# Second attention of a five-stage kernel: two heads share a bank in the exponent pass and in the narrow maxima, and a few work items change places

## The chip, the cores and the metric

The kernel runs on one core of one Trainium2 chip. The metric is device time in microseconds of one execution. The core has a matrix engine (PE, with its weight loads PEld), a vector engine (DVE), an activation engine (ACT), a general engine (POOL) and a queue engine that starts transfers (SP); they run on their own instruction streams and wait for each other through semaphores.

## The reference

Eight batches of 512 tokens with 128 features pass through attention (16 heads of 8 features), a mixture of 8 experts, a second attention, and a token-mixing layer, each with a layer norm and a residual. The change touches the second attention alone:

```python
def _L1_attn_ref(X, W_q, W_k, W_v, W_o):
    # D_MODEL 128, N_HEADS 16, N_GROUPS 4, D_K 8, HEADS_PER_GROUP 4
    Xr = rope(X)
    Q = (Xr @ W_q.T).reshape(b, s, N_HEADS, D_K).transpose(0, 2, 1, 3)
    K = (Xr @ W_k.T).reshape(b, s, N_GROUPS, D_K).transpose(0, 2, 1, 3)
    V = (Xr @ W_v.T).reshape(b, s, N_GROUPS, D_K).transpose(0, 2, 1, 3)
    Q = Q.reshape(b, N_GROUPS, HEADS_PER_GROUP, s, D_K)
    scores = jnp.einsum('bghsd,bgtd->bghst', Q, K) / jnp.sqrt(jnp.float32(D_K))
    mask = jnp.triu(jnp.ones((s, s), dtype=scores.dtype), k=1) * -1000000000.0
    attn = jax.nn.softmax(scores + mask, axis=-1)
    out = jnp.einsum('bghst,bgtd->bghsd', attn, V)
    ...
    return out @ W_o.T
```

It is causal, and the four heads of a group share their keys and values.

## The kernel before

`attention()` builds both attentions; the second has `causal=True` and is 8 batches long. Each engine runs a loop over steps b (one for each batch, with steps before and after for what leads and trails) and, within a step, over 16 **units** u = 0 to 15: group g = u // 4 of four heads and tile t = u % 4 of 128 keys. `run_steps` sets that loop; the order within it is written out by hand.

**Two passes.** For a softmax the row maxima are needed first. The *maxima pass* (lines `score`, L535, and `mask`, L545) multiplies a tile of 128 queries with all its allowed keys, one head for each matmul, into a bank; two banks form a pair (`PAIR_A`), there are two pairs, and DVE takes the maxima of a pair in one `TENSOR_REDUCE` (`maximum`, L698). At t = 0, 1, 2, 3 the heads are 512, 384, 256 and 128 keys wide. The maxima are negated, split into two bf16 parts (`split_max`), transposed by PE (item m0 to m3, one for each group), copied by DVE into `MT` (L757) and loaded by SP (L873) as extra rows of the query operand. The *exponent pass* (`score_t`, L505, and `mask_t`, L515) multiplies a tile of 128 keys with all later queries, with the maxima in those extra rows, into one of two single banks (`ONE_B[0]`, `ONE_B[1]`); ACT takes the exponent of each bank into `P` (L637), and `values` (L492) multiplies `P` with the values. A tile t is 512 − 128 t queries wide. The maxima pass runs 8 units ahead of the exponent pass (`LEAD`).

**One unit on PE** has two halves, of two heads each. In a half, j = 0 and 1: a maxima matmul of head j on rows 64 j of the array, an exponent matmul of head 1 − j on the other 64 rows, then two mask pieces for each of them, alternating, each of 64 columns. Between the halves stand the `values` of the unit before. Before a maxima matmul, PE waits until DVE has taken the pair's earlier maxima (`a_free`); before an exponent matmul, until ACT has read that bank (`p_ready`).

**Items.** Further work of a step goes through one more bank, `PM`, one item after another; each waits until the one before has been read out of it. `CAUSAL_MISC` says after which unit an item runs on PE (a number with .5: after the first half of the next unit): projections xT, q, k and v for later batches, m0 to m3, oT0 to oT3 (a group's output, transposed; DVE then divides it with `RECIPROCAL` L734 and a multiplication L737), xoT and out. ACT or DVE reads an item out in the unit after it. In `vector.unit` the readout of an item at a whole number stands at i = 0 and 1 of the next unit, around the reduce of i = 1; that of a half number at i = 2 and 3, around the reduce of i = 3.

**Beside it** DVE and POOL finish the expert layer for a later batch in steps 0 to 4: DVE weighs (unit 7), combines (10), takes statistics (11), normalises `YM` (after unit 14) and adds (after 15). Steps 7 and 8 also carry the first stages of the token mixing.

## Time and profile before

| | us |
|---|---|
| median of 3 runs | 1147.43 |
| all runs | 1147.23, 1147.43, 1155.89 |
| the profiled execution | 1146.04 |
| its span, first to last instruction | 1144.2 |

Busy shares of the span: PE 85%, DVE 78%, ACT 61%, POOL 50%. Two attentions of equal size, the expert layer and the mixing layer follow each other; the second attention's exponent pass starts at 698.9 us and ends near 1075 us. A row of a timeline gives start, duration, engine, line, operation, output and input, and in brackets the idle time before it with what ended it. Matmuls are pipelined, so the distance between the starts of two matmuls says more than one's duration.

### The profile page before, as it was taken

The numbers are of one execution on the slowest core, as the hardware profiler recorded it, in microseconds if no ns is written. First come the engines' busy times: TensorE is split into PE (matmuls) and PEld (weight loads), VectorE is DVE, ScalarE is ACT, GpSimd is POOL, SyncE is SP. The second block draws the span as 40 slices with busy tenths as digits, with TensorE's granted clock in tenths as the row PEclk, the third lists the DMA queues.
The fourth block names the chain that finished last, engine by engine and source line by source line (L and its number), as shares of the span: only waits on it lengthen the run. The fifth ranks groups of instructions, "written<-read, shape, count | busy, mean of one in ns | idle before, by whom it ended". The sixth has DMA issues, their size and how long they took to land.

```text
span 1144.2 us, 23161 instructions
## 1 busy us (share of the span) xinstructions
PE 969.3 (85%) x8129; PEld 474.5 (41%) x8129; DVE 889.0 (78%) x1977; ACT 698.9 (61%) x1415; POOL 576.3 (50%) x711
## 2 busy tenths in 40 slices
PE   1799999989999998519999967988999989999773
PEld 0223323323232322218877753454544444554452
DVE  4879989898988897336789896787878787777486
ACT  1278887777767687307777633655656566666532
POOL 1424446675849272542143857676667755311144
PEclk9989999999999999859999985899989899999667
DMA  8355372726444413215786752231221312300001
GB/s 208 102 157 151 136 205 82 224 102 177 125 153 137 141 71 129 99 59 185 249 260 223 233 132 73 41 97 46 53 68 38 89 37 44 78 3 3 1 29 46
DMA packets 86940, 128.30 MB, mean 112 GB/s; under 512 B 12324, under 2 KB 59684, under 8 KB 85796
## 3 DMA queue, kind: packets, MB, share of 16 engines
q1 hardware_dynamic: 82728, 118.42, 35.0%
q0 software_dynamic: 4096, 8.40, 2.5%
q8 instruction: 65, 1.06, 0.4%
q14 instruction: 51, 0.42, 0.1%
HBM read 64.13 MB, written 62.13 MB: 110 GB/s over the span
## 4 chain that ended last, share of the span: by engine, by line
PE 37%; DVE 9%; POOL 4%; issue 3%; ACT 3%; DMA 0%; POOLq 0%; DVEq 0%; ACTq 0%; SPq 0%
PE PV L492 6%; PE PS L535 5%; PE PS L505 3%; PE PS L1197 3%; PE PS L1199 3%; PE PS L1198 3%; PE PS L515 2%; PE PM L455 2%; PE PM L438 2%; DVE MX L698 1%; ACT arena L637 1%; PE PS L545 1%; DVE stat L252 1%; PE PM L441 1%; PE PV L1208 1%
## 5 line engine op out<-in xcount | busy, mean ns | idle before, releaser
L698 DVE TENSOR_REDUCE MX<-PS 128x2 f32<-128x1024 f32 (+3 forms) x512 | 516.7, 1015 | 123.5 <-PE PS L545 67.2
L637 ACT ACTIVATE arena<-PS 128x512 f32<-128x512 f32 (+3 forms) x1024 | 478.4, 519 | 193.2 <-PE PS L515 107.3
L505 PE MATMUL PS<-ops 50*128 50x512 bf16 (+3 forms) x1024 | 318.0, 361 | 29.0 <-ACT arena L637 20.7
L535 PE MATMUL PS<-ops 48*128 48x512 bf16 (+3 forms) x1024 | 312.2, 368 | 32.9 <-DVE MX L698 16.5
L492 PE MATMUL PV<-arena,VO 128*32 128x512 f32 (+3 forms) x2048 | 245.0, 552 | 1.2 <-ACT arena L637 1.2
L535 PEld LDWEIGHTS PS<-ops 48*128 48x128 bf16 x1024 | 82.0, 96 | 249.1 <-issue 168.8
L273 POOL TENSOR_TENSOR ve<-mv,eps 128x4 f32<-128x4 f32 x56 | 15.0, 267 | 242.9 <-DVE mv L261 242.8
L505 PEld LDWEIGHTS PS<-ops 50*128 50x128 bf16 x1024 | 88.0, 94 | 112.3 <-ACT arena L637 77.3
L545 PE MATMUL PS<-W 64*128 64x64 bf16 x1024 | 111.4, 199 | 0.0
L515 PE MATMUL PS<-W 64*128 64x64 bf16 x1024 | 110.0, 196 | 0.0
L515 PEld LDWEIGHTS PS<-W 64*128 64x128 bf16 x1024 | 89.6, 100 | 18.5 <-issue 5.6
L1320 DVE TENSOR_TENSOR HL<-H,HH 128x512 fp32r<-128x512 f32 x92 | 72.3, 785 | 20.8 <-ACT HH L1264 19.1
L545 PEld LDWEIGHTS PS<-W 64*128 64x128 bf16 x1024 | 78.5, 100 | 12.4 <-issue 5.8
L1297 POOL TENSOR_TENSOR ZL<-ZF,ZH 128x512 fp32r<-128x512 f32 x23 | 30.2, 1315 | 87.2 <-ACT ZH L1278 79.3
L1073 POOL DMA_INDIRECT grouped_rows<-ZB,SLOT x64 | 63.1, 987 | 19.5 <-issue 18.0
L1260 ACT ACTIVATE H<-PS,PARAMS 128x512 f32<-128x512 f32 x92 | 60.9, 693 | 10.6 <-PE PS L1199 10.5
L276 POOL TENSOR_TENSOR rstd<-ve,minus_half 128x4 f32<-128x4 f32 x56 | 59.8, 1068 | 4.4
L492 PEld LDWEIGHTS PV<-arena,VO 128*32 128x32 f32 x2048 | 41.3, 110 | 47.5 <-issue 39.1
L404 POOL TENSOR_TENSOR SPL<-QS,zero 128x512 bf16<-128x512 f32 (+1 forms) x30 | 31.6, 1052 | 53.4 <-ACT QS L605 48.7
L1429 POOL DMA_INDIRECT YG<-grouped_rows,SLOT x48 | 46.9, 976 | 14.4 <-issue 13.0
L438 PE MATMUL PM<-XNT,W 128*128 128x512 f32 (+1 forms) x64 | 41.7, 738 | 11.3 <-DVE XO L737 9.7
L455 PE MATMUL PM<-W,OT 128*128 128x128 f32 x256 | 45.1, 302 | 3.4 <-ACT XR L614 1.6
(176 smaller groups left out, 1573.6 us busy)
## 6 DMA issues: line engine op xcount, KB each, us to landing
WB<-expert_weights SPq DMA_DIRECT2D x46, 512.0 KB, 5.0
grouped_rows<-RT SPq DMA_DIRECT2D x80, 256.0 KB, 2.8
ops<-scratch_q SPq DMA_DIRECT2D x64, 192.0 KB, 4.5
expert_weights<-WST SPq DMA_DIRECT2D x8, 1024.0 KB, 6.8
scratch_q<-SPL SPq DMA_DIRECT2D x16, 384.0 KB, 2.6
ops<-scratch_k SPq DMA_DIRECT2D x32, 192.0 KB, 4.2
ZTK<-grouped_rows SPq DMA_DIRECT2D x23, 256.0 KB, 4.4
grouped_rows<-YOUT SPq DMA_DIRECT2D x23, 256.0 KB, 4.5
```

What stands on the lines that cost most here:

```text
L438: m = pe.matmul(PM[0:n_out, :], w(wt), XNT[:, b % 2, :], start=True, stop=True)
L455: m = pe.transpose(PM[:, i * 128:(i + 1) * 128], OT[:, i * 128:(i + 1) * 128], ident)
L492: m = pe.matmul(PV[32 * j:32 * j + 32, q0(t):T], VO[:, b % 2, t, kv, :], P[:, u % 4, j, q0(t):T], start=(t == 0), stop=(t == NT - 1))
L505: return pe.matmul(ONE_B[j][:, q0(t):T], KO[r, b % 2, keys_at(h), t * 128:(t + 1) * 128], QO[r, b % 2, h // 2, q0(t):T], start=True, stop= ...
L515: return pe.matmul(ONE_B[j][:, first:first + TILE_ROWS], CAUSAL[r, 1, piece, :], CAUSAL[r, 0, piece, at:at + TILE_ROWS], start=False, stop ...
L535: return pe.matmul(PAIR_A[j // 2][:, at:at + keys(i)], QO[r, b % 2, h // 2, i * 128:(i + 1) * 128], KO[r, b % 2, keys_at(h), 0:keys(i)], s ...
L545: return pe.matmul(PAIR_A[j // 2][:, first:first + TILE_ROWS], CAUSAL[r, 2, piece, :], CAUSAL[r, 0, piece, at:at + TILE_ROWS], start=False ...
L637: nc.scalar.activation(P[:, u % 4, 2 * half + j, q0(t):T], ONE_B[j][:, q0(t):T], ACT.Exp).then_inc(S["p_ready"], 1)
L698: nc.vector.tensor_reduce(MX[:, b % 2, g, i, :].rearrange("p (r k) -> p r k", r=2)[:, :, j // 2], PAIR_A[j // 2].rearrange("p (r s) -> p r ...
L1073: pool.indirect_dma_start(RS, bass.IndirectOffsetOnAxis(ap=SLOT[:, n, k, i:i + 1], axis=0), ZB[:, n % 3, i, :], None).then_inc(r_scattered ...
L1260: nc.scalar.activation(H[:, k, :], hidden_bank(k), ACT.Gelu, bias=bias1(n, k)).then_inc(e_h, 1)
L1320: nc.vector.tensor_tensor(HL[:, n % 2, k, :], H[:, k, :], HH[:, n % 2, k, :].bitcast(F32), ALU.subtract).then_inc(e_hl, 1)
```

## The change

Lines of the kernel before end in the 500s to 700s; in the changed kernel the same functions stand some 20 to 50 lines lower: `score` L567, `score_t` L529, `mask` L582 and L585, `mask_t` L543, `values` L513, the reduce L751, `RL` L784, `XO` L787, q and k L459, v L462.

- A count of *turns* replaces the fixed two halves: a group has 6 turns instead of 8 halves. Tiles t = 0 and 1 keep two, tiles t = 2 and 3 (*narrow*) have one.
- Exponent pass: a matmul covers half of the queries (256, or what is left) of **two heads** that share the keys, up to 512 columns in one bank, where it covered all queries of one head. A mask piece covers the diagonal block of both heads (2 × 64 columns) and stands in the first turn only. ACT takes the exponent of the bank in one instruction with two pieces on either side: 12 for a group instead of 16.
- Maxima pass: in a narrow unit two heads lie beside each other in a bank, so all four heads fill one pair; one reduce with 4 results for each row replaces two with 2; a mask piece covers both heads. The pair alternates with the turn, not with the half.
- `a_free` counts turns; the waits in PE, ACT, DVE and SP use the new count. For the first attention the counts come out as before, and the order of its instructions on all engines is the same in both kernels.
- Items: v moves from unit 15 to 7, oT0, oT1 and oT2 from 6.5, 10.5 and 14.5 to 6, 10 and 14.

```diff
-               5: ("m2", "attend"), 6.5: ("oT0", "attend"), 8: ("xT", "project"), 9: ("m3", "attend"),
-               10.5: ("oT1", "attend"), 11: ("q", "project"), 12: ("k", "project"), 13: ("m0", "prepare"),
-               14.5: ("oT2", "attend"), 15: ("v", "prepare")}
+               5: ("m2", "attend"), 6: ("oT0", "attend"), 7: ("v", "prepare"), 8: ("xT", "project"),
+               9: ("m3", "attend"), 10: ("oT1", "attend"), 11: ("q", "project"), 12: ("k", "project"),
+               13: ("m0", "prepare"), 14: ("oT2", "attend")}
...
+            TURNS_BEFORE = (0, 2, 4, 5) if causal else (0, 2, 4, 6)
+            GROUP_TURNS = 6 if causal else 8
+            HALF = T // 2
+            def narrow(t):
+                return causal and t >= NT // 2
+            def turns_of(t):
+                return range(1 if narrow(t) else 2)
+            def turn(b, u, half=0):
+                g, t = divmod(u, NT)
+                return (b * NG + g) * GROUP_TURNS + TURNS_BEFORE[t] + half
+            def span(t, half):
+                first = q0(t) + half * HALF
+                return first, min(first + HALF, T)
...
                 def score_t(b, u, half, j):
                     if (b, u, half) != (0, 0, 0):
-                        pe.wait_ge(S["p_ready"], (b * UNITS + u) * HG + half * 2 - j)
-                    r = rows_of(h % 2, 0, ROWS)
-                    return pe.matmul(ONE_B[j][:, q0(t):T],
-                                     KO[r, b % 2, keys_at(h), t * 128:(t + 1) * 128], QO[r, b % 2, h // 2, q0(t):T],
-                                     start=True, stop=not causal)
+                        pe.wait_ge(S["p_ready"], 2 * turn(b, u, half) - j)
+                    r = rows_of(j, 0, ROWS)
+                    tile = slice(t * 128, (t + 1) * 128)
+                    if causal:
+                        first, last = span(t, half)
+                        return pe.matmul(ONE_B[j][:, 0:2 * (last - first)], KO[r, b % 2, g, tile],
+                                         QO[r, b % 2, g * HG // 2:(g + 1) * HG // 2, first:last],
+                                         start=True, stop=half == 1)
...
+                def mask_t(u, j, piece):
+                    first, last = span(t, 0)
+                    dst = ONE_B[j][:, 0:2 * (last - first)].rearrange("p (k n) -> p k n", k=2)
+                    return pe.matmul(dst[:, :, at:at + TILE_ROWS], CAUSAL[r, 1, piece, :],
+                                     CAUSAL[r, 0, piece, at:at + TILE_ROWS].unsqueeze(1).to_broadcast(
+                                         [TILE_ROWS, 2, TILE_ROWS]), start=False, stop=piece == 1)
...
+                    if j == 0 and n >= 2:
+                        pe.wait_ge(S["a_free"], n - 1)
+                    r = rows_of(j, 0, TERM_ROWS)
+                    bank = PAIR_A[n % 2][:, j * 512:(j + 1) * 512]
+                    for k in range(2) if narrow(t) else (half,):
+                        h = g * HG + 2 * k + j
+                        at = k * HALF if narrow(t) else 0
+                        m = pe.matmul(bank[:, at:at + keys(i)], QO[r, b % 2, h // 2, i * 128:(i + 1) * 128],
+                                      KO[r, b % 2, keys_at(h), 0:keys(i)], start=at == 0, stop=not causal)
...
-                    for half in range(2):
+                    for half in turns_of(u % NT):
                         for j in range(2):
                             if ahead:
-                                a = score(*ahead, 2 * half + j)
+                                a = score(*ahead, half, j)
                             if "attend" in st:
                                 t = score_t(b, u, half, 1 - j)
                             for piece in range(2 if causal else 0):
                                 if ahead:
-                                    a = mask(ahead[1], 2 * half + j, piece)
-                                if "attend" in st:
-                                    t = mask_t(u, half, 1 - j, piece)
+                                    a = mask(*ahead, half, j, piece)
+                                if "attend" in st and half == 0:
+                                    t = mask_t(u, 1 - j, piece)
...
+                    n = turn(b, u, half)
+                    v.wait_ge(S["a_full"], 2 * (n + 1))
+                    if narrow(t):
+                        src = PAIR_A[n % 2].rearrange("p (r k s) -> p r k s", r=2, k=2)[:, :, :, 0:keys(i)]
+                    else:
+                        mx, src = mx[:, :, half], PAIR_A[n % 2].rearrange("p (r s) -> p r s", r=2)[:, :, 0:keys(i)]
+                    nc.vector.tensor_reduce(mx, src, AX.X, ALU.max).then_inc(S["a_free"], 1)
```

Three places show how the order moves. First PE, the second half of a unit with t = 2 and the values before it in order; L535 and L545 are the maxima pass, L505 and L515 the exponent pass. Before, this stretch runs twice in such a unit, once on either side of the values:

```order
L535 MATMUL PS<-ops 128x256
L505 MATMUL PS<-ops 128x256
L545 MATMUL PS<-W 128x64
L515 MATMUL PS<-W 128x64
L545 MATMUL PS<-W 128x64
L515 MATMUL PS<-W 128x64
L492 MATMUL PV<-arena,VO 32x384 x4
```

In the changed kernel the same place, once in the unit (L567, L582 maxima; L529, L543 exponent):

```order
L567 MATMUL PS<-ops 128x256 x2
L529 MATMUL PS<-ops 128x512
L582 MATMUL PS<-W 128x2x64
L543 MATMUL PS<-W 128x2x64
L582 MATMUL PS<-W 128x2x64
L543 MATMUL PS<-W 128x2x64
L513 MATMUL PV<-arena,VO 32x384 x4
```

Two maxima matmuls on the same rows now stand ahead of the exponent matmul, and no second half follows the values.

Second PE, the end of a step before: unit 15's last half, the item v (L441), and unit 0 of the next step.

```order
L535 MATMUL PS<-ops 128x128
L505 MATMUL PS<-ops 128x128
L545 MATMUL PS<-W 128x64
L515 MATMUL PS<-W 128x64
L545 MATMUL PS<-W 128x64
L515 MATMUL PS<-W 128x64
L441 MATMUL PM<-W,XNT 128x32 x4
L535 MATMUL PS<-ops 128x512
```

In the changed kernel v (L462) stands at the end of unit 7, behind that unit's values, and ahead of unit 8:

```order
L582 MATMUL PS<-W 128x2x64
L543 MATMUL PS<-W 128x2x64
L582 MATMUL PS<-W 128x2x64
L543 MATMUL PS<-W 128x2x64
L513 MATMUL PV<-arena,VO 32x256 x4
L462 MATMUL PM<-W,XNT 128x32 x4
L567 MATMUL PS<-ops 128x512
```

Third DVE, units 14 and 15 of a step that normalises `YM`, up to the first reduce of the next step. Before:

```order
L757 COPY MT<-PM 8x512
L698 TENSOR_REDUCE MX<-PS 128x2 x2
L281 TENSOR_SCALAR YM<-YM,mv,rstd 128x128 x4
L698 TENSOR_REDUCE MX<-PS 128x2
L734 RECIPROCAL RL<-PM 128x16
L698 TENSOR_REDUCE MX<-PS 128x2
L737 TENSOR_TENSOR XO<-PM,RL 128x4x32
L1460 TENSOR_TENSOR X<-X,YM 128x512
L698 TENSOR_REDUCE MX<-PS 128x2
```

In the changed kernel:

```order
L807 COPY MT<-PM 8x512
L751 TENSOR_REDUCE MX<-PS 128x4
L281 TENSOR_SCALAR YM<-YM,mv,rstd 128x128 x4
L784 RECIPROCAL RL<-PM 128x16
L751 TENSOR_REDUCE MX<-PS 128x4
L787 TENSOR_TENSOR XO<-PM,RL 128x4x32
L1510 TENSOR_TENSOR X<-X,YM 128x512
L751 TENSOR_REDUCE MX<-PS 128x2
```

Two reduces of two results each have become one of four in each of the two units; `RL` now stands directly behind `YM`. What stands beside the reduces keeps its order.

## Rows read from the trace of the kernel before

**Rows 1.** Busy time by engine in steps 3, 5 and 6 (columns in the first line)
```profile
core 0: us, PE busy (x) PEld busy (x) DVE busy (x) ACT busy (x) POOL busy (x), PEclk, DMA share, GB/s
...
845.50:892.50 47.00, 43.17 (x575) 22.60 (x576) 38.00 (x87) 28.70 (x73) 32.76 (x37) 0.94 0.23 60
...
939.60:984.20 44.60, 42.00 (x575) 22.13 (x576) 33.49 (x71) 28.74 (x73) 23.07 (x27) 0.96 0.20 50
984.20:1026.30 42.10, 39.47 (x567) 21.25 (x568) 31.81 (x62) 27.28 (x70) 5.63 (x7) 1.00 0.17 32
```

**Rows 2.** Timeline, PE, first exponent matmuls of units 14, 2, 4, 6, 8, 10, 12
```profile
838.12 0.28 PE L505 MATMUL PS<-ops 50*128 50x256 bf16 x1
...
852.68 0.28 PE L505 MATMUL PS<-ops 50*128 50x256 bf16 x1
...
856.96 0.39 PE L505 MATMUL PS<-ops 50*128 50x512 bf16 x1
...
862.72 0.28 PE L505 MATMUL PS<-ops 50*128 50x256 bf16 x1
867.44 0.37 PE L505 MATMUL PS<-ops 50*128 50x512 bf16 x1 [0.15 <-ACT arena L637]
...
872.92 0.28 PE L505 MATMUL PS<-ops 50*128 50x256 bf16 x1
...
879.11 0.39 PE L505 MATMUL PS<-ops 50*128 50x512 bf16 x1
```

**Rows 3.** Timeline, PE and ACT, units 6 and 7 of step 6
```profile
1000.39 0.85 PE L492 MATMUL PV<-arena,VO 128*32 128x384 f32 x8
...
1001.18 0.28 PE L535 MATMUL PS<-ops 48*128 48x256 bf16 x1
...
1001.36 0.27 PE L505 MATMUL PS<-ops 50*128 50x256 bf16 x1
...
1001.59 0.66 ACT L637 ACTIVATE arena<-PS 128x256 f32<-128x256 f32 x2 [0.69 <-PE PS L515]
...
1001.78 0.23 PE L535 MATMUL PS<-ops 48*128 48x128 bf16 x1
...
1002.03 0.23 PE L505 MATMUL PS<-ops 50*128 50x128 bf16 x1
...
1002.52 0.64 PE L492 MATMUL PV<-arena,VO 128*32 128x256 f32 x8
...
1003.09 0.66 PE L455 MATMUL PM<-W,OT 128*128 128x128 f32 x4
```

**Rows 4.** Timeline, PE, two pairs of a unit with t = 0 at full clock
```profile
833.92 0.39 PE L535 MATMUL PS<-ops 48*128 48x512 bf16 x1
...
834.21 0.38 PE L505 MATMUL PS<-ops 50*128 50x512 bf16 x1
```

**Rows 5.** Timeline, DVE and PE, around the end of step 2
```profile
840.78 2.05 DVE L281 TENSOR_SCALAR YM<-YM,mv,rstd 128x128 f32<-128x128 f32 x4
...
843.54 0.27 DVE L737 TENSOR_TENSOR XO<-PM,RL 128x128 f32<-128x128 f32 x1
...
843.86 1.68 PE L441 MATMUL PM<-W,XNT 128*128 128x32 f32 x8 [1.40 <-DVE XO L737]
845.47 0.60 PE L535 MATMUL PS<-ops 48*128 48x512 bf16 x1
```

**Rows 6.** Timeline, PE, item q in step 3 and item v in step 6
```profile
878.05 1.12 PE L438 MATMUL PM<-XNT,W 128*128 128x512 f32 x2 [0.78 <-DVE XO L737]
...
1025.27 1.08 PE L441 MATMUL PM<-W,XNT 128*128 128x32 f32 x8 [0.78 <-DVE XO L737]
```

**Rows 7.** Groups by form, DVE, 830.5 to 878 us: count, busy, mean ns
```profile
L698 DVE TENSOR_REDUCE MX<-PS 128x2 f32<-128x1024 f32 x8 | 9.8, 1222 | 5.8 <-PE PS L545 5.8
...
L698 DVE TENSOR_REDUCE MX<-PS 128x2 f32<-128x512 f32 x8 | 5.4, 671 | 0.6 <-PE PS L545 0.5
```

**Rows 8.** DMA issues: a small transfer of SP, KB each, us to landing
```profile
PARAMS<-params_dram SPq DMA_DIRECT2D x15, 4.0 KB, 2.5
```

## What I predict, and why

> **What bounds it now.** I read first the busy times by step, since nothing ahead of the second attention changes. A step of 47.0 us has PE busy 43.2, DVE 38.0, ACT 28.7 and POOL 32.8 us [rows 1]: PE looks like the bound. Then I read the distances between unit starts, and they say otherwise. Units 2 and 3 take 4.28 us together, 6 and 7 4.72, 10 and 11 6.19, and units 14, 15, 0 and 1 14.56 [rows 2]; two units of the same matmul sizes differ by up to 1.9 us, so a good part is waiting.
>
> The timeline of units 6 and 7 shows what for. A pair (one maxima and one exponent matmul of 256 columns with their masks) takes 0.18 us, from 1001.18 to 1001.36; the next unit's exponent matmul starts at 1002.03 although its maxima matmul was there at 1001.78, because ACT starts on the first bank at 1001.59 and needs 0.66 for both [rows 3]. At small t the two banks go back and forth between PE and ACT four times a unit, each time for little work. A second wait stands at a step's end: PE idles 1.40 us until 843.86 for the division of oT2, which sits behind 2.05 us of `YM` on DVE, and only then runs v [rows 5]. Behind it the 512-column matmul's row is 0.60 us long, against 0.39 at full clock [rows 4, 5]: the granted clock has fallen to its lower level, 1.2 GHz. Over step 3 it is 0.94 of full [rows 1].
>
> **Prices on PE.** At full clock a pair of 512 + 128 mask columns takes 0.29 us and one of 256 + 128 takes 0.18 [rows 3, 4]. That is 0.43 ns a column plus 0.015 us a pair. Were the two members not side by side, 1280 columns would cost 0.55, so they overlap.
>
> A narrow turn has, for each j, two maxima matmuls on the same rows, then the exponent matmul on the others. Issued in order, the exponent matmul starts when the second maxima matmul does. At t = 2 that is 256 + 512 + 256 mask columns for each j, 0.46 us, 0.92 a turn; at t = 3 half the matmul columns, 0.29 and 0.58. With full overlap it would be 0.70 and 0.47. Before, the four pairs cost 0.72 (four of 0.18) and 0.50. I take the in-order prices, since nothing suggests that a matmul passes another. At t = 0 and 1 a pair of the first turn is 512 + 256 columns, 0.35; one of the second is 0.27 and 0.22. A group's four turns there cost 2.38 us against 2.12 before (pairs of 0.29 and 0.24), 0.26 more; most of it lies under the ACT and DVE work that sets those units, and I book 0.3 a step. Values cost 0.79 us for 384 columns and 0.57 for 256 [rows 3], so 1.01 for 512 and 0.35 for 128; oT and xoT 0.6 [rows 3]; v 1.0 and q 1.06 [rows 2, 6].
>
> **Prices on DVE and ACT.** A reduce of 1024 elements takes 1.22 us, of 512 0.67 [rows 7]; the fixed part is 0.12. Two reduces fewer a group save 0.25, 1 us a step, on an engine with 9 us of slack: nothing by itself. ACT has 12 exponents a group instead of 16; it isn't the bound, so I count no gain and no loss beyond the waits that go.
>
> **The sum for a step with expert work.**
> - Units 2 and 3: 0.92 + 0.79 + 0.58 + 0.57 + 0.6 (xoT) = 3.46 against 4.28: −0.8. ACT no longer holds PE: its two exponents start some 0.23 us after a bank is full (1001.36 to 1001.59 [rows 3]) and run under the 0.79 us of values.
> - Units 6 and 7: the same with oT0 in place of xoT, and then v, which waits for oT0's division. On DVE a reduce (0.67) and the multiplication (0.27 [rows 5]) stand between unit 7's turn and that; with 0.25 for the signal 1.2 us, of which 0.57 are covered by values: wait 0.65. Sum 3.46 + 0.65 + 1.0 = 5.1 against 4.72: +0.4. v's cover at unit 15 was none; here it has a new wait.
> - Units 10 and 11: 3.46 + 0.65 + 1.06 (q) = 5.2 against 6.19: −1.0.
> - Units 14 to 1, counted from unit 14. PE: turn 0.92, values 0.79, oT2 0.6: 2.3; unit 15: 0.58 + 0.57: 3.45; unit 0's first turn 0.7 and values 0.35: 4.5. Its second turn waits for unit 15's reduce. DVE: unit 14's reduce from 1.2 to 2.4, `YM` 2.05 to 4.4, RL 0.27 (as XO), the reduce 0.67: 5.3. So PE goes on at 5.35, turn 0.54, oT3 0.6: 6.5. Unit 1 needs the reduce of unit 0's first turn: XO 0.27, the addition to X 0.6 (512 elements, half a reduce of 1024), reduce 1.22 after 5.3: 7.3. Then 0.7, 1.01, 0.44 and m1 0.3 (512 columns, 0.22, and their loads): 9.8 against 14.56: −4.8. Of this about 2.4 is v and its wait.
> - Late next: the extra query rows. m1's copy into `MT` on DVE follows unit 1; with a reduce and statistics ahead of it, it ends some 1.5 us into unit 2. From there SP's two issues and the landing take about 3 us (2.5 for a transfer of that size [rows 8]), so 4.5 us after unit 2's start, where unit 4 starts after 3.5. I book +0.5, with something of DVE's lag in it; below nothing to above 1.0.
>
> −0.8 + 0.4 − 1.0 − 4.8 + 0.5 + 0.3 = −5.4 us. Five steps (0 to 4) have this: −27. Steps 5 and 6 have no `YM`: their last units lose the narrow waits (0.8), v (1.0) and its wait (0.78 [rows 6]), the others as above: −3.4 each, −7. Step 7 has no v and carries mixing: −2. In all −36 us. From the profiled execution's 1146.0 us this gives **1110 us**; the median of the runs is 1.4 us above that execution.
>
> The clock is kept as it is. Bounds: a granted share of 0.94 means 12% of a step at half rate, 2.8 us of PE work lost in each. If the waits that remain are too short to lower it, up to 2.8 us a step come back (−20 in all); if the new waits at units 1, 7 and 11 lower it as the one at 15 did, as much is lost.
>
> **A rule that speaks against it.** Until now the matmuls of both passes read and write runs of columns without a gap; the changed mask pieces write two runs of 64 and read one run twice, and no row shows such a matmul. Priced by the nearest row, a piece of 128 columns costs between one stream (0.055 us) and two (0.11). In issue order a group has four tiles with two such pieces for each j, 4 × 2 × 2 × 128 = 2048 columns; at twice the price 0.88 us more, 3.5 a step, 26 in all. I take one stream, since a run of 64 columns is as long as today's pieces, which run at column rate (a pair with four of them 0.18). The Trainium skill ("PSUM — Partial Sum Buffer", Specifications) says that any non-contiguous access pattern slows matmuls significantly, without a figure. By that rule the time would be near the rival's 1136 below; no row here shows it either way.
>
> **Rivals.**
> - *DVE comes back as the wait* (0.17). DVE keeps 37 of its 38 us and a step would last 41.6, so it would be busy 89% of the time. Where statistics or weighing stand ahead of a reduce (units 2, 5, 6, 7), PE waits for a pair as at unit 0. Four waits of 0.65 a step take 2.6: 18 in all, **1128**. For it: the 9 us of slack fall to 4. Against it: two pairs of banks still lie between them.
> - *More than I count* (0.12): narrow turns overlap fully (−0.33 a group, 1.3 a step) and the clock gets back half of its loss (1.4): **1090**.
> - *Two-piece masks cost double* (0.08): 1110 + 26 = **1136**.
> - *Slower: uneven pairs no longer overlap* (0.07). If a matmul with a gap, or one of other length, runs alone, a group streams all its columns one after another (5120, 4096, 3072 and 2048 at t = 0 to 3), 6.2 us, where I count 3.9 (2.38 + 0.92 + 0.58): 2.3 a group, 9.2 a step. Less the 5.4 won it is +3.8 a step, **1174**. It decides from 1.35 us a group, about 60% of the overlap lost. Against it: equal pairs overlap today [rows 3, 4]; whether unequal ones do no row shows.
> - *It doesn't do what it says* (0.06): the narrow units' waits move to the bank of the next turn of t = 0, still with ACT, and the clock falls more often: **1146**.
>
> **How the numbers follow.** The forecast has 0.50. 1% is 11.5 us, about what a measurement of this kernel can tell from no change, so faster means below 1134.6. The forecast, the DVE wait and the better case lie below (0.79), and half of the doubled masks, whose time stands at the limit: 0.83. The other half and no change: 0.10. Slower: 0.07. The range takes the better case and the DVE wait with the clock's bounds around the forecast: from 1088 to 1137; it leaves out the slower case, no change and the tails, about 0.2.
>
> **What would show it.** Right: units 2 and 3 near 3.5 us and units 14 to 1 near 10, v within 1.3 us of unit 7's last values, no PE wait for ACT in narrow units, steps 1 to 4 near 41.6 us, DVE at 37 us in each. Pairs: the distance from the first maxima matmul of a narrow turn to its values, 0.92 and 0.58. Wrong: mask rows with two pieces spaced like 256 columns; exponent matmuls starting only when the maxima matmuls end; a granted clock below 0.9 in steps 1 to 4; waits of the first exponent matmul of units 0 and 4 for the rows from `MT` of over 1 us.

## The result, and the profile after

The changed kernel takes **1110.57 us** (median of 4 runs, 1107.18 to 1114.05) against 1147.33 us before in the same session: ratio 0.967, interval 0.960 to 0.974. The forecast was 1110, in the range 1088 to 1137.

From here on the *stage* is the time from the first to the last exponent matmul of the second attention, and a *unit sum* is the distance between the first exponent matmuls of two units, as in [rows 2], here as the median of steps 1 to 4 (units 14 to 1: of the three step ends between them; the 14.56 of [rows 2] is one of these, their median before is 15.3).

| profiled execution, us | before | after |
|---|---|---|
| whole execution | 1146.04 | 1107.18 |
| stage begins / ends | 698.9 / 1075.4 | 692.0 / 1037.4 |
| stage | 376.5 | 345.4 |
| step 0 to 7 | 52.3 46.6 47.7 47.0 47.2 44.5 42.1 49.1 | 48.6 42.9 42.3 42.2 41.1 42.2 41.9 44.3 |

The two profiles differ by 38.9 us, and only 31.1 of them lie in the stage. The stage began 6.9 us earlier: 2.7 us of that had come by the end of the first attention and some 3.5 more in the expert layer, whose instructions are the same in both kernels. Over the fourteen traces of this study that beginning lies between 691.0 and 701.7 us: this is what one execution differs from the next. So the change itself won about 31 us in this pair of traces.

Steps 3 to 6 of the changed kernel, busy times by engine (columns as in [rows 1], which has steps 3, 5 and 6 of before):

```profile
core 0: us, PE busy (x) PEld busy (x) DVE busy (x) ACT busy (x) POOL busy (x), PEclk, DMA share, GB/s
...
825.80:868.00 42.20, 39.34 (x460) 20.61 (x460) 36.93 (x77) 26.41 (x57) 31.38 (x37) 0.96 0.28 66
868.00:909.10 41.10, 37.39 (x461) 19.88 (x462) 37.73 (x80) 26.45 (x57) 33.02 (x38) 1.00 0.28 68
909.10:951.30 42.20, 37.34 (x462) 19.93 (x464) 34.22 (x69) 26.44 (x57) 23.57 (x28) 1.00 0.23 54
951.30:993.10 41.80, 40.68 (x452) 20.99 (x452) 30.01 (x54) 25.36 (x54) 5.63 (x7) 0.84 0.17 35
```

In step 4 (the second of them) DVE is busy 37.73 of 41.10 us, PE 37.39: DVE is now as full as PE. The granted clock is 1.00 in steps 4 and 5 and 0.84 in step 6, which therefore won only 0.3 us.

The reduces of the narrow units, by form in step 4 (count, busy, mean ns):

```profile
L751 DVE TENSOR_REDUCE MX<-PS 128x4 f32<-128x1024 f32 x4 | 4.8, 1200 | 0.0
...
L751 DVE TENSOR_REDUCE MX<-PS 128x4 f32<-128x512 f32 x4 | 2.5, 633 | 0.0
```

They cost what their elements cost [rows 7], once instead of twice half.

Units 10 and 11 of step 4, timeline of PE; they have the turns of units 6 and 7, for which [rows 3] stands before:

```profile
894.07 0.28 PE L567 MATMUL PS<-ops 48*128 48x256 bf16 x1
894.13 0.39 PE L529 MATMUL PS<-ops 50*128 50x512 bf16 x1
894.19 0.27 PE L567 MATMUL PS<-ops 48*128 48x256 bf16 x1
894.30 0.22 PE L582 MATMUL PS<-W 64*128 64x128 bf16 x1
...
894.36 0.21 PE L582 MATMUL PS<-W 64*128 64x128 bf16 x1
...
894.89 0.85 PE L513 MATMUL PV<-arena,VO 128*32 128x384 f32 x8
...
896.26 0.23 PE L567 MATMUL PS<-ops 48*128 48x128 bf16 x1
...
896.82 0.64 PE L513 MATMUL PV<-arena,VO 128*32 128x256 f32 x8
897.87 1.13 PE L459 MATMUL PM<-XNT,W 128*128 128x512 f32 x2 [0.41 <-DVE XO L787]
```

A turn takes 0.82 us at t = 2 (894.07 to 894.89) and 0.56 at t = 3 (896.26 to 896.82). The exponent matmul starts at 894.13, before the second maxima matmul at 894.19. Mask pieces of two times 64 columns follow each other after 0.06 us. The last row is q.

The step end, the place of [rows 5], from step 4 to 5 (timeline of SP, DVE and PE):

```profile
905.03 1.58 SPq L893 DMA_DIRECT2D scratch_q<-SPL  x3
905.08 0.40 DVE L807 COPY MT<-PM 8x512 bf16<-8x512 bf16 x1
906.54 3.46 DVE L281 TENSOR_SCALAR YM<-YM,mv,rstd 128x128 f32<-128x128 f32 x4
906.58 0.28 PE L529 MATMUL PS<-ops 50*128 50x256 bf16 x1
906.65 1.28 SPq L923 DMA_DIRECT2D ops<-MT  x2
907.71 0.39 PE L567 MATMUL PS<-ops 48*128 48x512 bf16 x1
909.10 0.39 PE L529 MATMUL PS<-ops 50*128 50x512 bf16 x1 [1.01 <-DMA ops<-MT]
910.09 0.62 DVE L751 TENSOR_REDUCE MX<-PS 128x4 f32<-128x512 f32 x1
910.77 0.39 PE L567 MATMUL PS<-ops 48*128 48x512 bf16 x1 [0.53 <-DVE MX L751]
912.69 0.33 PE L567 MATMUL PS<-ops 48*128 48x384 bf16 x1 [0.65 <-DVE MX L751]
```

Three things are to be seen. `YM` takes 3.46 us, not 2.05 [rows 5]. Unit 0's first exponent matmul waits until 909.10 for the rows of m0: they lie in `MT` at 905.48, but SP is busy with q's transfer to `scratch_q` and issues their load only at 906.65. And unit 0's second turn (910.77) needs unit 15's reduce (910.09), which stands behind `YM`.

The waits of the whole stage in the changed kernel (total us, times, longest):

```profile
PE PS L529 <- DMA ops<-MT: 11.3, 9, 2.3
...
PE PS L529 <- ACT arena L684: 7.2, 8, 3.8
...
PE PS L567 <- DVE MX L751: 5.8, 8, 1.3
...
PE PM L462 <- DVE XO L787: 5.1, 7, 0.8
```

Before, PE waited 39 times for ACT here (14.9 us), 7 times for v's division (11.5), and never so long for a row from `MT` (0.8, by the weight loads alone). Of the nine waits for rows from `MT`, six are for m0's rows, at unit 0 of steps 1 to 6 (1.0 to 2.3 us each, 8.5 together). The others are for m1's rows at unit 4 (1.98 us in step 0, 0.48 in step 3) and 0.34 us in step 7.

### The profile page after: what moved, and what is told of

The parts are those of the page before. It is cut to its first block, busy times and chain, and to the rows that moved or that the text cites. A ratio compares the mean times of both kernels' runs of the same rounds, so it can differ in the third digit from the quotient of the medians.

```text
span 1105.4 us, 20665 instructions
## 1 busy us (share of the span) xinstructions
PE 932.2 (84%) x7233; PEld 455.0 (41%) x7233; DVE 884.7 (80%) x1913; ACT 680.5 (62%) x1287; POOL 574.4 (52%) x711
## 4 chain that ended last, share of the span: by engine, by line
PE 30%; DVE 14%; POOL 4%; issue 3%; ACT 2%; DMA 1%; SPq 0%; POOLq 0%; DVEq 0%; ACTq 0%
PE PV L513 4%; DVE MX L751 4%; PE PS L567 4%; PE PS L1247 3%; PE PS L1249 3%; PE PS L1248 3%; PE PS L529 2%; DVE stat L252 2%; PE PM L459 1%; DVE YM L281 1%; PE PM L501 1%; PE PV L1258 1%; DVE HL L1370 1%; PE PV L1288 1%; ACT arena L684 1%
## 5 line engine op out<-in xcount | busy, mean ns | idle before, releaser
L751 DVE TENSOR_REDUCE MX<-PS 128x2 f32<-128x1024 f32 (+2 forms) x448 | 506.2, 1137 | 102.2 <-PE PS L567 48.5
L684 ACT ACTIVATE arena<-PS 128x512 f32<-128x512 f32 (+1 forms) x896 | 460.1, 568 | 178.4 <-PE PS L543 82.1
L567 PE MATMUL PS<-ops 48*128 48x512 bf16 (+3 forms) x1024 | 293.7, 364 | 35.5 <-DVE MX L751 18.8
L513 PE MATMUL PV<-arena,VO 128*32 128x512 f32 (+3 forms) x2048 | 243.5, 549 | 1.2 <-ACT arena L684 1.2
L533 PE MATMUL PS<-ops 50*128 50x512 bf16 x512 | 169.9, 393 | 13.8 <-DMA ops<-MT 7.4
L567 PEld LDWEIGHTS PS<-ops 48*128 48x128 bf16 x1024 | 72.4, 96 | 236.9 <-issue 156.3
L529 PE MATMUL PS<-ops 50*128 50x512 bf16 (+1 forms) x384 | 122.9, 368 | 18.8 <-DMA ops<-MT 11.3
L1123 POOL DMA_INDIRECT grouped_rows<-ZB,SLOT x64 | 63.1, 987 | 19.5 <-issue 18.0
L533 PEld LDWEIGHTS PS<-ops 50*128 50x128 bf16 x512 | 40.2, 93 | 66.5 <-ACT arena L684 50.9
L543 PE MATMUL PS<-W 64*128 64x128 bf16 x512 | 65.9, 224 | 0.0
L513 PEld LDWEIGHTS PV<-arena,VO 128*32 128x32 f32 x2048 | 40.9, 109 | 49.8 <-issue 37.3
L425 POOL TENSOR_TENSOR SPL<-QS,zero 128x512 bf16<-128x512 f32 (+1 forms) x30 | 31.5, 1051 | 48.2 <-ACT QS L646 43.6
L585 PE MATMUL PS<-W 64*128 64x64 bf16 x512 | 55.4, 200 | 0.0
L529 PEld LDWEIGHTS PS<-ops 50*128 50x128 bf16 x384 | 35.3, 95 | 40.7 <-ACT arena L684 21.0
L459 PE MATMUL PM<-XNT,W 128*128 128x512 f32 (+1 forms) x64 | 40.9, 725 | 9.0 <-DVE XO L787 7.4
L585 PEld LDWEIGHTS PS<-W 64*128 64x128 bf16 x512 | 43.6, 102 | 10.1 <-issue 3.9
```

Source lines behind the costliest of these rows:

```text
L513: m = pe.matmul(PV[32 * j:32 * j + 32, q0(t):T], VO[:, b % 2, t, kv, :], P[:, u % 4, j, q0(t):T], start=(t == 0), stop=(t == NT - 1))
L529: return pe.matmul(ONE_B[j][:, 0:2 * (last - first)], KO[r, b % 2, g, tile], QO[r, b % 2, g * HG // 2:(g + 1) * HG // 2, first:last], star ...
L533: return pe.matmul(ONE_B[j][:, :], KO[r, b % 2, keys_at(h), tile], QO[r, b % 2, h // 2, :], start=True, stop=True)
L543: return pe.matmul(dst[:, :, at:at + TILE_ROWS], CAUSAL[r, 1, piece, :], CAUSAL[r, 0, piece, at:at + TILE_ROWS].unsqueeze(1).to_broadcast( ...
L567: m = pe.matmul(bank[:, at:at + keys(i)], QO[r, b % 2, h // 2, i * 128:(i + 1) * 128], KO[r, b % 2, keys_at(h), 0:keys(i)], start=at == 0, ...
L585: return pe.matmul(bank[:, first:first + TILE_ROWS], CAUSAL[r, 2, piece, :], eye, start=False, stop=piece == 1)
```

## The experiments

Each kernel was profiled and timed beside the kernel before; the stage and the unit sums are those of its one profiled execution. The medians of kernels with like unit sums (the change, single masks, exponent first) lie up to 6 us apart and their stages up to 3.6 us from the changed kernel's, so the unit sums decide more than the totals. The three rows with a short `YM` leave work out, so their times are no times of a usable kernel.

| us | time | ratio [interval] | stage | units 2+3 | 6+7 | 10+11 | 14 to 1 |
|---|---|---|---|---|---|---|---|
| before | 1147.3 | 1 | 376.5 | 4.28 | 4.72 | 6.19 | 15.3 |
| items alone | 1125.2 | 0.980 [0.972, 0.989] | 357.0 | 4.28 | 4.75 | 5.10 | 13.3 |
| pairs alone | 1117.8 | 0.973 [0.966, 0.980] | 358.3 | 3.69 | 3.69 | 5.07 | 15.3 |
| items, exponent pairs | 1112.9 | 0.968 [0.961, 0.976] | 353.4 | 3.90 | 4.80 | 4.96 | 14.2 |
| items, narrow maxima | 1108.8 | 0.968 [0.960, 0.976] | 348.1 | 4.09 | 5.01 | 4.87 | 10.9 |
| the change | 1110.6 | 0.967 [0.960, 0.974] | 345.4 | 3.66 | 5.12 | 4.81 | 11.0 |
| single masks | 1104.5 | 0.966 [0.958, 0.974] | 342.6 | 3.62 | 5.13 | 4.83 | 11.2 |
| exponent first | 1105.4 | 0.963 [0.956, 0.970] | 349.0 | 3.81 | 5.12 | 4.81 | 12.6 |
| m0 first | 1106.3 | 0.964 [0.957, 0.972] | 340.1 | 3.61 | 5.12 | 4.81 | 11.05 |
| short `YM` | 1107.5 | 0.964 [0.958, 0.971] | 349.6 | 3.71 | 5.12 | 4.95 | 11.6 |
| items, short `YM` | 1106.2 | 0.965 [0.960, 0.970] | 343.1 | 4.28 | 4.75 | 5.10 | 10.4 |
| m0 first, short `YM` | 1094.3 | 0.955 [0.950, 0.960] | 327.7 | 3.72 | 5.13 | 5.25 | 8.95 |
| m0 first, `YM` spread | 1099.4 | 0.956 [0.952, 0.960] | 338.2 | 3.73 | 5.12 | 4.81 | 10.1 |
| the same without pairs | 1103.7 | 0.962 [0.958, 0.965] | 339.5 | 4.07 | 4.75 | 5.10 | 10.1 |

### The change in its parts

**Items alone**: the kernel before with the new table of items.

```diff
-  14.5: ("oT2", "attend"), 15: ("v", "prepare")}
+  7: ("v", "prepare"), ... 14: ("oT2", "attend")}
```

> The kernel before with the changed places of v, oT0, oT1 and oT2 and nothing else. Theory (the two parts add up): v and its wait leave unit 15 (2.4 us a step), q's wait at unit 11 shrinks (0.8), v at unit 7 costs 1.0 and some wait (0.3): 1.9 us a step, 13 in all, ratio to before near 0.989; units 2 and 3 stay at 4.3 us together. Rival (the gain is the items', since the clock falls behind the wait at unit 15): 4 us a step, 28 in all, ratio near 0.976.

**Pairs alone**: the changed kernel with the old table, the same lines turned round.

> The changed kernel with the items at their places of before. Theory: the narrow units keep their gain (units 2 and 3 at 3.5 us), v stands behind YM again: 23 us of 36 remain, ratio to before near 0.980. Rival (the gain is the items'): ratio near 0.993. Rival (DVE's lag at a step's end eats what the narrow units win, as it has less time): ratio 1.0.

**Exponent pairs** with the new items, maxima by halves as before:

```diff
-                    for k in range(2) if narrow(t) else (half,):
+                    for k in (half,):
```

> The changed kernel with the maxima pass as before: two turns of two heads in narrow units, two reduces. Theory (the exchange between PE and ACT is what narrow units waited for): nearly all of the gain stays, 0 to 8 us given back (1 us of DVE a step, one more wait for a pair), ratio to before 0.967 to 0.975. Rival (the narrow maxima matter as much, since PE waits for a pair to be read): half is given back, ratio near 0.984.

**Narrow maxima** with the new items, one head for each exponent matmul as before:

```diff
-                        return pe.matmul(ONE_B[j][:, 0:2 * (last - first)], KO[r, b % 2, g, tile],
+                    return pe.matmul(ONE_B[j][:, q0(t):T], KO[r, b % 2, keys_at(h), tile],
```

> The changed kernel with the exponent pass as before: one head for each matmul and bank, 16 exponents a group; narrow maxima and items as changed. Theory: the exchange with ACT stays, so the time is that of the items alone within 4 us, ratio near 0.987; units 2 and 3 at 4.1 us or more. Rival (maxima matter as much): ratio near 0.978.

Items and pairs each give more than half of the 31 us (19.5 and 18.2 of the stage); together they don't add up. Over the items, the exponent pairs win 3.6 us, the narrow maxima 8.9, both 11.6. The items alone came out nearer their rival (0.976) than their theory (0.989), the pairs alone better than their theory (0.980). The exponent pairs' total lies inside their theory's range, but their stage keeps only 23.1 of the 31.1 us. That the narrow maxima alone would bring almost the whole gain was expected neither by their theory nor by their rival, and it doesn't fit an ACT that holds PE in the narrow units. The gain is at the step end: 10.9 us where items alone have 13.3 and exponent pairs 14.2. There the items alone show this (timeline, PE and DVE, step 2 to 3):

```profile
837.48 3.10 DVE L281 TENSOR_SCALAR YM<-YM,mv,rstd 128x128 f32<-128x128 f32 x4
...
840.66 0.36 DVE L698 TENSOR_REDUCE MX<-PS 128x2 f32<-128x256 f32 x1
...
841.17 0.37 PE L535 MATMUL PS<-ops 48*128 48x512 bf16 x1 [2.56 <-DVE MX L698]
```

Unit 0's *first* maxima matmul waits 2.56 us. With two halves in a narrow unit it needs the pair that unit 15's first half filled, whose reduce (840.66) is behind `YM`. With one pair for a narrow unit it needs unit 14's, reduced ahead of `YM`; only the second turn needs unit 15's. By the waits, PE lost 16.3 us in 9 waits for a reduce with items alone, 17.4 in 9 with exponent pairs, 4.7 in 7 with narrow maxima, 5.8 in 8 with the change. The pairs alone leave v at unit 15, where it waits for the division behind `YM` (18.2 us in 7 waits, 3.4 the longest); that is why they win in units 2 to 11 and nothing at the end.

**Items alone with a short `YM`**, to test that reading: the lump is taken away rather than passed.

```diff
-  normalise(v, ROUTE, ..., c_rstd, (n + 1) * 2, c_ln)
+  normalise_tile(v, ROUTE, ..., c_ln, NT - 1)      # n >= 3
```

> The kernel before with the new item places (as in the run with the items alone), and of the four YM tiles that DVE normalises behind unit 14 in steps 0 to 4 only the last is done; the output differs. Question: why do the narrow maxima alone give nearly all of the change at a step's end? Theory A: because with one pair of banks for each narrow unit PE runs through units 14 and 15 without a reduce that stands behind YM on DVE. Then taking YM away does the same for the old two-halves units: unit 15 falls from 4.00 us (items alone) to 2.3 to 2.7, units 14 to 1 from 13.31 to 11.0 to 11.8, the exponent stage from 357.0 to 348 to 351 us, the time to about 1117. Theory B: the narrow maxima gain through fewer matmuls, masks and reduces and the shorter YM does nothing here either (as beside the changed kernel): unit 15 stays over 3.5, the stage over 355 us.

The first theory holds, by more than it said: units 14 to 1 take 10.4 us, the stage 343.1, without a single pair of heads. This run also takes work from DVE; that the place of the work is enough, with all of it done (and m0's load moved too), the last run below shows. The same place:

```profile
823.78 0.34 DVE L281 TENSOR_SCALAR YM<-YM,mv,rstd 128x128 f32<-128x128 f32 x1
...
824.20 0.36 DVE L698 TENSOR_REDUCE MX<-PS 128x2 f32<-128x256 f32 x1
...
824.71 0.37 PE L535 MATMUL PS<-ops 48*128 48x512 bf16 x1 [0.15 <-DVE MX L698]
```

### The prices of a narrow turn

**Single masks**: each two-piece mask as two of 64 columns without a gap.

```diff
-  pe.matmul(dst[:, :, at:at + TILE_ROWS], ..., eye.to_broadcast([TILE_ROWS, 2, TILE_ROWS]), ...)
+  for k in range(2):
+      pe.matmul(dst[:, k, at:at + TILE_ROWS], ..., eye, ...)
```

> The changed kernel with each two-piece mask matmul issued as two of 64 columns, one run each. Theory (a two-piece mask streams at column rate): the same columns, so the changed kernel's time within 3 us, or up to 6 more for the additional instructions. Rival (a piece with a gap costs double, the Trainium skill's rule on access patterns in "PSUM — Partial Sum Buffer"): up to 26 us less than the changed kernel.

**Exponent first**: in narrow turns the exponent matmul is issued ahead of the two maxima matmuls.

```diff
+  swap = causal and narrow(u % NT)
-  if ahead:
+  if ahead and not swap:
       a = score(*ahead, half, j)
   t = score_t(b, u, half, 1 - j)
+  if ahead and swap: a = score(*ahead, half, j)
```

> The changed kernel with the exponent matmul ahead of the two maxima matmuls in narrow turns. Theory of the prediction (issue order holds the exponent matmul back): a narrow turn falls from 0.92 to 0.70 us and from 0.58 to 0.47, 1.3 us a step, 9 us less than the changed kernel. Rival (on other rows it starts at once anyway, as the changed kernel's timeline has it 0.06 us behind the first maxima matmul): no change, within 3 us.

Neither changes the sums of units 6 and 7 or 10 and 11 by more than 0.02 us (5.13 and 4.83; 5.12 and 4.81): a mask piece with a gap costs its columns once, and what is issued first on the other rows hardly matters (a turn at t = 2 takes 0.77 us instead of 0.82, and the unit sums keep nothing of it). The doubling in the first rival is the bound that the prediction set, not a figure of the page. The totals are 6 and 5 us below the changed kernel's, by the ratios 0.966 and 0.963 against 0.967 with intervals that overlap: no difference is shown.

### The step end of the changed kernel

**m0 first**: SP issues the load of m0's rows ahead of q's transfers.

```diff
-  if u == (12 if b != OPENING_STEP and not causal else 14) and "project" in st:
+  if u == (15 if causal and b != OPENING_STEP else ...) and "project" in st:
       to_scratch(b, 0)
```

> The changed kernel with SP's transfers of q to scratch behind the load of m0's rows instead of ahead of it. Theory (in steps 0 to 4 DVE sets unit 0's second turn, m0's rows only its first): unit 15 falls from 2.5 us to about 1.3 but unit 0 grows by as much; steps 5 and 6, where the rows come last, win 2 us each: 1 to 5 us less than the changed kernel. Rival (m0's rows set the end of every step): 1.2 us in each of five steps and 2.3 in two, 11 us less.

The rows' wait goes, and the other limit takes its place (timeline, SP, DVE and PE, step 2 to 3):

```profile
823.28 1.25 SPq L923 DMA_DIRECT2D ops<-MT  x2
...
824.31 3.46 DVE L281 TENSOR_SCALAR YM<-YM,mv,rstd 128x128 f32<-128x128 f32 x4
...
825.73 0.39 PE L529 MATMUL PS<-ops 50*128 50x512 bf16 x1
...
827.86 0.62 DVE L751 TENSOR_REDUCE MX<-PS 128x4 f32<-128x512 f32 x1
...
828.54 0.39 PE L567 MATMUL PS<-ops 48*128 48x512 bf16 x1 [1.68 <-DVE MX L751]
```

Units 14 to 1 stay at 11.05. Where there is no `YM` (step 5 to 6) they fall from 13.5 to 9.0, and step 6 from 41.9 to 37.6 us (1.65 of that is the clock in its units 8 and 9, of which more below).

**Short `YM`** beside the changed kernel, the same edit as above:

> The changed kernel with three of the four tiles of YM's normalisation left out in steps 0 to 4 (so these rows are not normalised). Theory (YM, 3.46 us on DVE in the changed kernel, holds unit 15's reduce and with it unit 0's second turn): units 14 to 1 take about 1 us less in steps 0 to 4, until m0's rows hold them: 3 to 7 us less than the changed kernel. Rival (m0's rows alone set it): no change.

At first this looked like no gain: the median is 11.6. Step by step the end takes 10.1, 10.1, 13.4, 11.6, 11.6 us (after: 12.6, 11.0, 12.9, 11.0, 11.0). The rows of m0 still come late, and the long ones run at the lower clock afterwards. The stage is even 4 us longer than the changed kernel's, since units 8 and 9 of steps 3 to 5 also stood at the lower clock (7.65 us each against 5.45). Neither limit can be priced alone, so both were taken away.

**m0 first and short `YM`**:

> The changed kernel with two edits at a step's end: SP issues the load of m0's rows ahead of q's scratch transfers, and of the four YM tiles only the last is done in steps 0 to 4 (output differs). Each alone left units 14 to 1 in steps 1 to 4 at 11.05 and 11.57 against 11.04 us. Theory A (two limits end together: m0's rows hold unit 0's first exponent matmul until about the same moment at which the reduce behind YM frees the banks): together they give what neither gives, units 14 to 1 near 9.6 us (11.04 less the 1.4 us wait for the rows), the stage near 335 us, the time near 1100. Theory B (PE's own work, at the lower of its clock levels after the waits, is what is left there): units 14 to 1 stay above 10.7, the stage at 340 us or more.

Together they give what neither gives: all seven step ends take 8.93 to 8.99 us, the stage falls to 327.7. The first theory is right, by more than it said. It is also what the ends without `YM` take (8.97, 8.93), so nothing of either limit is left.

**m0 first and `YM` spread**, one tile behind each of units 12 to 15, with all work done:

```diff
-  if u == 14:
-      scale_combined(v, n)
+  if u in (12, 13, 14, 15):
+      normalise_tile(v, ROUTE, ..., c_ln, u - 12)
```

> A version of the changed kernel: m0's rows are loaded ahead of q's scratch transfers, and the four YM tiles stand one behind each of units 12 to 15 in place of four behind unit 14. Theory A (the lump behind unit 14 is what delays the reduces; DVE has slack in units 12 and 13): units 14 to 1 fall from 11.04 to 9.6 to 10.3 us, units 12 and 13 grow by 0.5 at most, the stage is near 336 us, the time 1099 to 1103. Theory B (DVE is busy 92% of a step, so the work only delays other reduces): units 12 to 1 together as before, the stage near 340 us as with m0 first alone, the time 1104 to 1108.

10.1 us at each of the five step ends with `YM`, and **1099.4 us**, 11 less than the changed kernel. The tiles do not cost the same (timeline, POOL and DVE, step 2):

```profile
816.41 1.16 POOL L426 TENSOR_TENSOR RES<-QS,SPL 128x512 f32<-128x512 f32 x1
817.65 1.10 POOL L427 TENSOR_TENSOR SPL<-RES,zero 128x512 bf16<-128x512 f32 x1
...
820.06 1.03 POOL L425 TENSOR_TENSOR SPL<-QS,zero 32x512 bf16<-32x512 f32 x1
...
822.39 1.08 POOL L427 TENSOR_TENSOR SPL<-RES,zero 32x512 bf16<-32x512 f32 x1
...
817.52 0.33 DVE L281 TENSOR_SCALAR YM<-YM,mv,rstd 128x128 f32<-128x128 f32 x1
820.00 1.17 DVE L281 TENSOR_SCALAR YM<-YM,mv,rstd 128x128 f32<-128x128 f32 x1
822.57 0.98 DVE L281 TENSOR_SCALAR YM<-YM,mv,rstd 128x128 f32<-128x128 f32 x1
824.38 0.40 DVE L281 TENSOR_SCALAR YM<-YM,mv,rstd 128x128 f32<-128x128 f32 x1
```

The first begins between two operations of POOL (816.41 + 1.16 = 817.57, and 817.65) and takes 0.33. The second and third end 0.08 us after POOL's L425 (820.06 + 1.03 = 821.09) and L427 (823.47).

**The same without pairs**: the kernel before with the new items, m0 first and `YM` spread.

> The kernel before, one head for each matmul and bank everywhere, with three edits: the new item places, m0's rows loaded ahead of q's scratch transfers, and the four YM tiles one behind each of units 12 to 15. It is the version of the run with m0 first and YM spread (1099.4 us, stage 338.2) less all pairing of heads, and it asks what the pairing is worth once the lump on DVE and the late rows are gone. Theory A (the pairing won mainly because it let PE pass the lump): little is left, units 14 to 1 near 10.4 us against 10.12, units 2 and 3 at 4.28, the stage 341 to 345 us, the time 1101 to 1107. Theory B (the pairing by itself saves PE and DVE work worth 9 to 12 us of the stage, as it did over the items alone): the stage is 347 to 350, the time 1108 to 1113.

Its step ends with `YM` take 10.1 us as well, its stage is 1.3 us longer, its time 4.3; the intervals overlap. So once the step end is mended, the pairing of heads is worth about 0.5% (0.956 against 0.962), and the intervals leave room for nothing and for 1%. The stages understate it: in the profiled execution with pairs units 8 and 9 stood at the lower clock in steps 0, 4 and 6, 5.7 us in all, which the one without pairs did not; everywhere else the pairs are 7.0 us ahead. Of what the pairing won over the items alone (11.6 us of the stage), 8.6 came at the five ends with `YM`: that part was the way past the lump.

## Why the prediction was right, and where it was not

**The total** was right: 36.8 us between the medians, 36 forecast. The working was worth about 31 of them in the traces; part of the agreement is the difference between executions, and part is luck, since terms cancel. Over the whole stage the seven step ends won 15.1 us where the sum has some 29, and units 2 and 3 won 3.8 where it has 5.6. Against that units 10 and 11 won 9.9 (7 forecast), step 7 from its unit 2 on 4.8 (2), and the units with t = 0 and 1 won about 1 us where the bookings of +0.3 and +0.5 a step make a loss of over 5.

**Units 6 and 7** (+0.4 forecast, +0.40 measured) came as worked out. **Units 2 and 3** won 0.62 instead of 0.8: the 3.66 is the median of 3.47 and 3.53, as worked out, and of 3.79 (at a granted clock of 0.85) and 4.13 (with the wait of 0.48 us for m1's rows). v's new wait was priced at 0.65 us and is 0.78. In **units 10 and 11** q waits 0.41 where 0.65 was booked: 4.81 against 5.2.

**In-order pricing of a narrow turn** was wrong in its mechanism and not dear: 0.82 and 0.56 us, between the in-order prices (0.92 and 0.58) and full overlap (0.70 and 0.47). The step's sentence that nothing suggests that a matmul passes another is contradicted by the starts at 894.07, 894.13 and 894.19, and by the run with the other order. The difference, some 0.1 us for two units, is too small to show in the total. A slip stands beside it: by the prediction's own price the pairs of a second turn at t = 0 and 1 cost 0.29 and 0.235 us, not 0.27 and 0.22, 0.07 a group.

**The rule that spoke against the change** did not bear out. Mask rows follow each other at 0.06 us for 128 columns, and single pieces change nothing. The Trainium skill ("PSUM — Partial Sum Buffer", Specifications) says that any non-contiguous access pattern slows matmuls significantly; for outputs in two runs of 64 fp32 values the traces here disagree.

**Units 14 to 1** were the mis-sized term: 11.0 us by the median (11.0 to 12.9 in the five ends with `YM`), forecast 9.8. Together these five ends won 14.3 us where 24 were forecast. The chain was the right one (unit 0's second turn waits for unit 15's reduce behind `YM`), with two sizes off. `YM` was taken at 2.05 us [rows 5], and it takes 3.46, because it now lies nearly whole beside POOL's split of k (to 909.65); in the step of [rows 5] POOL's last split operation ended at 842.24, within it. That step was the exception: in the four other steps of the kernel before, `YM` took 2.79 us, as in step 0 (timeline, DVE, before):

```profile
746.39 2.79 DVE L281 TENSOR_SCALAR YM<-YM,mv,rstd 128x128 f32<-128x128 f32 x4
```

So about half of the missing 1.4 us was to be read before the change. And the late rows were looked for at m1 and unit 4 (+0.5), while they came at m0 and unit 0: q's transfer, which waits for POOL, stands ahead in SP's queue. Before, q's transfer was issued 1.5 us ahead of m0's copy (837.59 and 839.06), and v and its wait covered the landing; now it is issued with the copy (905.03 and 905.08), and the cover went with v. At unit 4 the +0.5 for m1's rows is there in step 3 (0.48 us) and in no other of steps 1 to 7.

**What bounds it** was read wrongly in one sentence. "The timeline ... shows what for: ACT" is true of the narrow units, where the pairs alone, with the items at their old places, win 0.59 us (units 2 and 3), 1.03 (6 and 7) and 1.12 (10 and 11); PE's waits for ACT fell from 39 to 8. But of the 31.1 us about half (15.1) was won at the step ends, and there DVE's order counts more than its load: with all work done and `YM` spread, the ends take 10.1 us with pairs or without. The 9.9 us of units 10 and 11 are mostly the items' (8.2 with the items alone). "Two reduces fewer ... nothing by itself" is true of the work, but halving the pairs lets PE run one turn further before it needs the reduce behind the lump.

**Steps 5 to 7**: −2.4 and −0.3 us where −3.4 each was forecast, −4.8 where −2. At the end of step 5 m0's rows are again late, here with no `YM` to cover it:

```profile
951.28 0.61 PE L529 MATMUL PS<-ops 50*128 50x512 bf16 x1 [2.19 <-DMA ops<-MT]
```

After 2.19 us of idling PE stands at the lower level, 1.2 GHz, for some 7 us (step 6's first slices, busy and clock):

```profile
951.00:958.00 7.00, 6.72 (x51) 3.15 (x51) 3.94 (x7) 3.81 (x7) 0.00 (x0) 0.51 0.12 28
958.00:974.80 16.80, 16.02 (x213) 9.45 (x209) 12.42 (x26) 10.34 (x24) 3.23 (x5) 1.00 0.36 74
974.80:982.00 7.20, 7.14 (x55) 3.12 (x57) 4.61 (x8) 4.09 (x10) 2.39 (x3) 0.53 0.00 0
```

The last stretch is units 8 and 9, where PE is busy throughout. What stands ahead of it is v's new wait at the end of unit 7:

```profile
972.17 1.08 PE L462 MATMUL PM<-W,XNT 128*128 128x32 f32 x8 [0.78 <-DVE XO L787]
```

Units 8 and 9 took 7.10 us here against 5.45 in steps 1 to 5. It goes with that wait. In the seven kernels with both pairings and the new items the wait is 0.76 to 0.79 us in each step, and units 8 and 9 stood at the lower clock in 9 of their 42 steps 1 to 6, at 1.65 to 2.2 us each. In the other seven kernels PE waits for v there 0.37 us or less, or v stands elsewhere, and it happened in none of 42. The prediction had this as a bound (new waits that lower the clock), at no cost in the sum.

With m0 first, and no fall in units 8 and 9, step 6 took 37.6 us, 4.5 less than before: the forecast's −3.4 was there to be had.

**Rivals.** DVE did come to 92% of step 4 (89% was that rival's figure), but its four waits behind statistics did not come: two pairs of banks still lay between. The other rivals' signs (doubled masks, pairs that no longer overlap, a clock below 0.9 in steps 1 to 4) did not appear. One sign of being wrong did: waits of 1.0 to 2.3 us for rows from `MT` at unit 0 of steps 1 to 6, and 1.98 at unit 4 of step 0.

**Open**: why the stage of like kernels differs by 3 us either way. It goes with which step ends, and which units 8 and 9, fall to the lower clock. With both limits taken away the differences between step ends vanish; units 8 and 9 also stay at full clock in steps 1 to 6 of the pairs alone, where v stands at unit 15, but with six steps that only suggests v's wait as the cause of the second kind and doesn't show it. What decides either in a given step no run shows.

## What to carry to other kernels

When a change moves work, list what ran in the shadow of the wait that goes: here a small transfer behind another in a queue had been hidden by the very stall that was removed. A lump on an engine that is not the bound costs what waits behind it in order, so split it, or move it, before the work around it is rebuilt. Before a duration goes into a sum, read it in every step: here `YM` took 2.05 us in one and 2.79 in four. And where two limits end within a microsecond of each other, remove both in one run; each alone shows nothing.

## What the runs showed of the hardware

- A DVE `TENSOR_SCALAR` of 128 x 128 fp32 in SBUF takes 0.33 to 0.35 us between POOL's tensor operations or beside its indirect transfers, and up to 1.31 beside its tensor operations. Over the fourteen traces 127 of these tiles are of the first kind; of the 164 longer ones 163 end 0.07 to 0.1 us after a tensor operation of POOL. That fits the Trainium skill ("SBUF — State Buffer", Who interferes with whom): a DVE `tensor_scalar` can take a pair of ports that it shares with this engine, and one instruction holds the pair to its end. The same four tiles took 1.11, 2.05, 2.79, 3.10 and 3.46 us, by how much of POOL's split lay beside them.
- A matmul on the other half of the array's rows started 0.06 us ahead of one that was issued before it on the first half (894.13 and 894.19), and changing the order of issue moved the sums of units 6 and 7 and of 10 and 11 by no more than 0.01 us.
- A two-piece output of 2 x 64 fp32 columns ran at the rate of one piece of 128.
- PE could start on the extra rows about 2.5 us after SP began to issue their load (906.65 to 909.10). SP's three issues of a larger transfer ahead of it took 1.58 us, and the load stood behind them for 1.2 us after its rows lay in `MT` (905.48 to 906.65).
